# A delta-rule recurrence computed on block-diagonal stationary matrices, with the expert tiles begun earlier

## The chip, the cores and the metric

The kernel runs as one program on one core of a Trainium2 chip. The metric is the device time of one execution in microseconds (us). Its engines are PE (TensorE, matmuls; PEld are its weight loads), DVE (VectorE), ACT (ScalarE), POOL (GpSimd) and SP (SyncE, which here only issues DMAs). Each works through its own queue in order; they wait for each other by semaphores.

## The reference, cut to what matters

Two layers over 2048 tokens of 128 channels. The change lies in the second. Its attention has 4 heads of 32 channels, 8 sequences of 256 tokens, and chunks of 32 tokens, so 8 chunks in a row:

```python
q = l2norm(q); k = l2norm(k); v = v * beta[..., None]; kb = k * beta[..., None]
att = jnp.where(tri, 0.0, -(kb @ jnp.swapaxes(k, -1, -2)))
for i in range(1, chunk):                      # the substitution
    upd = jnp.einsum('bhnj,bhnjk->bhnk', att[..., i, :], att)
    att = att.at[..., i, :i].add(upd[..., :i])
att = att + jnp.eye(chunk)
u = att @ v; w = att @ kb
def step(S, xs):                               # the recurrence over chunks
    q_i, k_i, u_i, w_i = xs
    local = jnp.where(strict, 0.0, q_i @ jnp.swapaxes(k_i, -1, -2))
    u_adj = u_i - w_i @ S
    o_i = q_i @ S + local @ u_adj
    return (S + jnp.swapaxes(k_i, -1, -2) @ u_adj, o_i)
```

Beside it run two FIR filters over v (3 and 31 taps), a gate network on [x, filters, recurrence output], and a mixture of experts: each token goes to 2 of 8 experts (128 to 256 to 128 channels), and the results are added with weights.

## The kernel before, in words

`order_two` writes one list of steps for the second layer, `TWO`; every engine walks through it and does its part of each step, some of them a few places later (`LATE`). Steps that matter: `gr` (products of keys with keys and queries), `sub` 2 to 15 (the substitution of 16x16 blocks, on DVE), `fl`/`fs` (FIR filters on PE from pieces that SP copies, `stack`, L638), `bi` and `bo` (the off-diagonal block, L941 and L951), then for chunk n and half u (4 sequences each) `r0` (w @ S), `r1` (u_adj), `rs` (S) and `ro` (o). Each is sixteen 32x32 products, four heads by four sequences, in `products` (L885), `ro` twice that; DVE or ACT takes the result out of PSUM (L1436, L1444, L1452, L1710). A matmul in f32 is two records in the trace, each with a weight load.

The experts are 39 tiles of 128 sorted tokens: `x1` (SP fetches the weights, L596 and L603, ACT the rows), `h1` (a PE transpose, L716, copied by ACT), `g1` (L1013, then tanh on ACT and two DVE operations, L1550 and L1554), `y1` (L1021, L1022, scaled by DVE, L1144, stored by SP, L623). Weights have four buffers, so `x1` j waits for `g1` j-4. The tiles are merged into the list between two steps that PLAN['ffn'] names, by the weights of PLAN['weights']. The gate network comes in four parts of two chunks: `ga` (a DVE transpose of the recurrence's output), `ht`, `hid` (L878 and L988), `lg`, `pr`, `cb`, `nm`, and at the end `fin`. `back1` gathers the experts' results (POOL) and adds them (DVE).

## Time and profile before

| what | value |
|---|---|
| three runs | 678.43, 678.68 and 673.98 us, median 678.43 |
| profiled execution | 673.98 us, its span 673.9 us |
| PE busy | 519.5 us (77%) |
| DVE busy | 453.6 us (67%) |
| ACT, POOL busy | 206.2 us (31%), 181.0 us (27%) |

The span is the time from the first instruction to the last in that execution.  Times of stretches below are from the span's start.

### The profile page before, as it was taken

How to read it: one execution, taken by the hardware profiler on the slowest of the kernel's cores; microseconds unless marked ns; L12 is line 12 of the kernel's file. 1: busy time of each engine (PE TensorE's matmuls, PEld its weight loads, DVE VectorE, ACT ScalarE, POOL GpSimd, SP SyncE). 2: the span in 40 equal slices, each digit the busy share in tenths (PEclk: the TensorE clock that was granted, in tenths of full speed). 3: DMA queues.
4: the chain of work that ended last, by engine and by line, in shares of the span. 5: the costliest groups of instructions: out<-in, count | busy, mean ns of one | idle time of the engine just before them, and what ended most of it. 6: DMA issues, size and time to landing. Idle time of an engine off the chain costs nothing.

```text
span 673.9 us, 17842 instructions
## 1 busy us (share of the span) xinstructions
PE 519.5 (77%) x7491; PEld 356.3 (53%) x7491; DVE 453.6 (67%) x927; ACT 206.2 (31%) x369; POOL 181.0 (27%) x147
## 2 busy tenths in 40 slices
...
GB/s 227 156 152 164 55 55 115 72 95 62 155 56 105 61 121 115 9 13 44 16 5 64 60 133 18 112 98 15 132 182 172 186 174 155 136 37 38 62 36 31
DMA packets 79183, 62.26 MB, mean 92 GB/s; under 512 B 10080, under 2 KB 72320, under 8 KB 79104
## 3 DMA queue, kind: packets, MB, share of 16 engines
...
## 4 chain that ended last, share of the span: by engine, by line
PE 46%; DVE 18%; issue 11%; SPq 5%; ACT 4%; DMA 3%; POOL 2%; another core or an unknown queue 0%; DVEq 0%; ACTq 0%; POOLq 0%
PE ps L898 6%; PE ps L846 5%; PE ps L1013 4%; DVE small L1207 3%; DMA BIG<-in_wd 3%; SPq L638 3%; DVE small L1170 3%; DVE BIG L1175 3%; PE ps L854 2%; PE ps L914 2%; PE ps L885 2%; PE ps L744 2%; PE ps L797 2%; PE ps L932 2%; PE ps L1021 2%
## 5 line engine op out<-in xcount | busy, mean ns | idle before, releaser
L1798 POOL TENSOR_TENSOR BIG<-BIG,small 128x2048 f32<-128x2048 f32 x14 | 51.5, 3685 | 190.2 <-DVE small L1183 190.2
L1780 POOL DMA_INDIRECT xs<-BIG,small x48 | 54.5, 1135 | 38.3 <-DVE small L1098 24.3
L1835 POOL TENSOR_TENSOR BIG<-BIG 128x512 f32<-128x512 f32 x4 | 4.8, 1210 | 161.8 <-DVE BIG L1501 161.8
L1013 PE MATMUL ps<-BIG 128*128 128x128 f32 x312 | 44.9, 289 | 3.0 <-DVE BIG L1144 1.9
L846 PEld LDWEIGHTS ps<-BIG 128*128 128x128 f32 x368 | 44.7, 192 | 3.4
L846 PE MATMUL ps<-BIG 128*128 128x128 f32 x368 | 44.7, 275 | 0.0
L898 PE MATMUL ps<-XT,BIG 128*128 128x512 f32 x96 | 44.1, 618 | 0.0
L1170 DVE TENSOR_REDUCE small<-ps 128x64 f32<-128x1024 f32 x32 | 39.0, 1218 | 7.2 <-PE ps L744 7.2
L1787 POOL DMA_INDIRECT BIG<-ys,small x32 | 31.8, 994 | 41.3 <-PE ps L885 26.9
L1013 PEld LDWEIGHTS ps<-BIG 128*128 128x128 f32 x312 | 40.4, 202 | 4.2 <-ACT BIG L1583 3.1
L1207 DVE TENSOR_REDUCE small<-ps 128x8 f32<-128x1024 f32 x32 | 37.7, 1217 | 7.0 <-PE ps L775 5.5
L1639 ACT ACTIVATE BIG<-ps 128x1024 f32<-128x1024 f32 x32 | 31.0, 1020 | 34.1 <-PE ps L797 30.9
L1175 DVE TENSOR_TENSOR BIG<-ps,small 128x1024 f32<-128x1024 f32 x32 | 39.2, 1225 | 1.1
L1743 ACT ACTIVATE BIG<-ps 128x256 f32<-128x256 f32 x39 | 14.9, 383 | 75.2 <-PE ps L1013 75.2
L1181 DVE TENSOR_REDUCE small<-BIG 128x128 f32<-128x2048 f32 x16 | 36.3, 2271 | 0.0
L1144 DVE TENSOR_SCALAR BIG<-ps 128x128 f32<-128x128 f32 x62 | 17.7, 285 | 27.4 <-PE ps L1022 16.1
L1550 DVE SCALAR_TENSOR_TENSOR BIG<-BIG,ps 128x256 f32<-128x256 f32 x39 | 16.3, 417 | 28.0 <-ACT BIG L1743 28.0
L914 PE MATMUL ps<-BIG 128*32 128x512 f32 x256 | 29.9, 619 | 5.4 <-DMA BIG<-BIG 5.4
L1615 ACT ACTIVATE BIG<-BIG 128x1024 f32<-128x1024 f32 x32 | 32.2, 1051 | 3.0 <-DVE BIG L1175 3.0
L1035 DVE STREAM_TRANSPOSE BIG<-BIG 128x512 f32<-128x512 f32 (+2 forms) x25 | 27.2, 1105 | 8.6 <-issue 3.7
L898 PEld LDWEIGHTS ps<-XT,BIG 128*128 128x128 f32 x96 | 18.8, 198 | 23.6 <-issue 23.6
L885 PE MATMUL ps<-KV,BIG 32*32 32x32 f32 x1408 | 22.7, 195 | 9.3 <-issue 6.8
...
## 6 DMA issues: line engine op xcount, KB each, us to landing
...
BIG<-in_wg SPq DMA_DIRECT2D x39, 128.0 KB, 2.2
BIG<-in_wu SPq DMA_DIRECT2D x39, 128.0 KB, 2.3
BIG<-in_wd SPq DMA_DIRECT2D x39, 128.0 KB, 2.5
...
```

The costliest lines, as they stand in the source:

```text
L846: t = e.matmul(bank(step)[:, i:i + 128], WT[j % NWT][:, o + i:o + i + 128], XsT[j % 2], start=False, stop=(i == 384))
L885: t = e.matmul(bank(step)[r, 32 * b:32 * b + 32], c4(lhs)[r, 4 * u + b, n, :], rhs[r, 4 * u + b, :], start=(k == 0), stop=(k == len(parts) ...
L898: t = e.matmul(bank(s)[:, :], WC[:, v, j, :], XT[:, 2 * c:2 * c + 2, j:j + 256], start=(j == 0), stop=(j == 3))
L914: t = e.matmul(bank(s[:2])[32 * i:32 * i + 32, :], LG[:, i, g, :], x, start=(g == 0), stop=(g == 7))
L1013: t = e.matmul(bank(s)[:, i:i + 128], WT[(NTL[0] + j) % NWT][:, i:i + 128], XsT[(NTL[0] + j) % 2], start=True, stop=True)
L1170: own.after(e.tensor_reduce(MX[v], x, AX, ALU.max))
L1175: e.tensor_tensor(o, x, bc_last(MX[v], 16), ALU.subtract).then_inc(s_empty(step), 1)
L1181: own.after(e.tensor_reduce(zz[i], P[n % 3].rearrange("p (l r) -> p l r", r=16), AX, ALU.add))
L1207: e.tensor_reduce(M16[i][:, 8 * v:8 * v + 8], unit(step).rearrange("p (h s) -> p h s", s=128), AX, ALU.max).then_inc(s_empty(step), 1)
L1615: e.activation(p, p, ACT.Exp).then_inc(exp_done, 1)
L1780: e.indirect_dma_start(XSd[L], bass.IndirectOffsetOnAxis(ap=posi[:, 16 * k + n:16 * k + n + 1], axis=0), xn[:, n, :], None).then_inc(d_sca ...
L1798: e.tensor_tensor(v, v, bc_last(zz[i], 16), ALU.mult).then_inc(p_ready, 1)
```

## The change

The recurrence now keeps R, U and S transposed and as block-diagonal 128x128 matrices, one for each sequence (`Rd`, `Ud`, `Sd`), with one 32x32 block for each head; their other parts are cleared once by POOL. A product of all four heads is one matmul with such a matrix as the stationary operand and 32 or 64 columns moving. After each product DVE turns the result back into diagonal blocks by four transposes of 32 partitions (`turned`). The new state and the output come out of the same product (`rs` has 64 columns a sequence); a new step `sp` clears that bank with a product of zeros and adds S and q @ S into it. `ro` goes. `r0` also adds the values times beta by a product with the identity; those are now made in channel order by POOL from a tanh that ACT takes from the beta banks. The output arrives in channel order, so that `hid` reads it without the DVE transpose `ga`, which is still there for `cb`. A group of `gr` now holds one chunk of all sequences. The tiles are merged in from `sub` 10 on, no longer from `bi` 6 on.

```diff
 PLAN = {'fir': (('gr', 7), ('dout',)),
- 'ffn': (('bi', 6), ('ro', 5, 1)),
- 'gates': (23, 42, 48),
+ 'ffn': (('sub', 10), ('rs', 5, 1)),
+ 'gates': (21, 40, 46),
  'width': (19, 15, 14),
  'lags': (5, 3, 2),
- 'weights': {'gr': 0.05, 'sub': 0.85, 'bi': 0.65, 'bo': 1.1, 'r0': 1.25, 'r1': 1.1, 'rs': 0.5, 'ro': 0.5},
+ 'weights': {'gr': 0.05, 'sub': 0.85, 'bi': 0.65, 'bo': 1.1, 'r0': 1.25, 'r1': 1.1, 'rs': 1.0},
  'lags0': (4, 3, 2),
- 'back': ('ro', 5, 1),
+ 'back': ('rs', 5, 1),
  'ahead': ('r1', 7, 0),
  'ffn0': (('lmm', 1, 0), ('bucket', 7))}
...
-rec = [(k, n, u) for n in range(8) for k in ("r0", "r1", "rs", "ro") for u in range(2) if (k, n) != ("rs", 7)]
+rec = [(k, n, u) for n in range(8) for k in ("r0", "sp", "r1", "rs") for u in range(2) if n or k != "sp"]
...
-elif s[0] in ("bo", "r1") or (s[0] == "r0" and s[1]):
-    psum.plan(s, (3, 7)[wide % 2])
-    wide += 1
+elif s[0] == "rs":
+    psum.plan(s, (3, 7)[s[2]])
 elif s[0] == "fl" and s[2] == 0:
     psum.plan(s[:2], (3, 7)[s[1] % 2])
...
 SG = take(128).rearrange("p (i n) -> p i n", i=4)
+b128 = lambda a: a.rearrange("p (b x) -> p b x", b=4)
+Rd, Ud = ([b128(WT[2 * k + u][:, 512:1024]) for u in range(2)] for k in range(2))
+Sd = [b128(KV1[:, 128:640]), b128(take(512))]
...
-def products(step, u, parts, n):
-    for b in range(4):
-        for h in range(4):
-            r = slice(32 * h, 32 * h + 32)
-            for k, (lhs, rhs) in enumerate(parts):
-                t = e.matmul(bank(step)[r, 32 * b:32 * b + 32], c4(lhs)[r, 4 * u + b, n, :], rhs[r, 4 * u + b, :],
-                             start=(k == 0), stop=(k == len(parts) - 1))
-    t.then_inc(s_full(step), 1)
+def both(x, y):
+    return bass.AP(x.tensor, x.offset, [list(x.ap[0]), [y.offset - x.offset, 2], [1, 32]])
...
     elif k == "r0":
         _, n, u = s
+        w.wait_ge(vbt_ready, 2)
+        w.wait_all(psum.free(s))
+        t = e.matmul(bank(s)[:, 0:128], ident[:, :], fv(VbT)[:, 4 * u:4 * u + 4, 32 * n:32 * n + 32], start=True, stop=(n == 0))
         if n:
-            w.wait_ge(psum.empty(("rs", n - 1, u)))
-            w.wait_all(psum.free(s))
-            products(s, u, [(kbT, St[n % 2])], n)
+            w.wait_ge(s_turned[u], n)
+            for b in range(4):
+                t = e.matmul(bank(s)[:, 32 * b:32 * b + 32], Sd[u][:, b, :], c4(kbT)[:, 4 * u + b, n, :], start=False, stop=(b == 3))
+        t.then_inc(s_full(s), 1)
+    elif k == "sp":
+        _, n, u = s
+        w.wait_ge(irep_ready, 1)
+        w.wait_ge(zeros_ready, 7)
+        w.wait_all(psum.free(("rs", n, u)))
+        w.wait_ge(s_turned[u], n)
+        full = bank(("rs", n, u))[:, 0:256].rearrange("p (b x) -> p b x", b=4)
+        e.matmul(bank(("rs", n, u))[:, 0:256], onesb[:, :], blank, start=True, stop=False)
+        for b in range(4):
+            e.matmul(full[:, b, :], Sd[u][:, b, :], both(Irep[:, 0:32], c4(qnT)[:, 4 * u + b, n, :]), start=False, stop=False)
     elif k == "r1":
         _, n, u = s
-        if n:
-            w.wait_ge(psum.empty(("r0", n, u)))
-        else:
-            w.wait_ge(r0_ready, u + 1)
-            for g in (6, 7):
-                w.wait_ge(psum.empty(("bo", g)))
-        w.wait_all(psum.free(s))
-        products(s, u, [(TT, Rr)], n)
+        w.wait_ge(psum.empty(("r0", n, u)))
+        w.wait_ge(psum.empty(("bo", n)))
+        w.wait_all(psum.free(s))
+        for b in range(4):
+            t = e.matmul(bank(s)[:, 32 * b:32 * b + 32], Rd[u][:, b, :], n8(TT)[:, n, 4 * u + b, :], start=True, stop=True)
+        t.then_inc(s_full(s), 1)
     elif k == "rs":
         _, n, u = s
         w.wait_ge(psum.empty(("r1", n, u)))
-        w.wait_all(psum.free(s))
-        products(s, u, [(KNh, Ut[n % 2])], n)
-    elif k == "ro":
-        _, n, u = s
-        w.wait_ge(psum.empty(("r1", n, u)))
-        if n:
-            w.wait_ge(psum.empty(("rs", n - 1, u)))
-        w.wait_all(psum.free(s))
-        products(s, u, ([(qnT, St[n % 2])] if n else []) + [(LT, Ut[n % 2])], n)
+        if n == 0:
+            w.wait_all(psum.free(s))
+        for b in range(4):
+            kn, lt = c4(KNh)[:, 4 * u + b, n, :], n8(LT)[:, n, 4 * u + b, :]
+            t = e.matmul(bank(s)[:, 64 * b:64 * b + 64], Ud[u][:, b, :], both(kn, lt), start=(n == 0), stop=(n == 0 or b == 3))
+        t.then_inc(s_full(s), 1)
...
-        w.wait_ge(gather_ready, m + 1)
-        e.matmul(bank(s)[:, :], wf1[:, 3, 128 * j:128 * j + 128], part(DELf, m), start=False, stop=True).then_inc(s_full(s), 1)
+        for n in (2 * m, 2 * m + 1):
+            for u in range(2):
+                w.wait_ge(psum.empty(("rs", n, u)))
+        e.matmul(bank(s)[:, :], wf1[:, 3, 128 * j:128 * j + 128], part(OT, m), start=False, stop=True).then_inc(s_full(s), 1)
...
+def turned(dst, src):
+    for h in range(4):
+        r = slice(32 * h, 32 * h + 32)
+        t = e.transpose(dst[r, :, 32 * h:32 * h + 32], src[r, :, :])
+    return t
...
-            to_heads(TMP[:, 512 * c:512 * c + 512], bank(step)[:, :]).then_inc(s_empty(step), 1)
+            to_heads(TMP[:, 512 * c:512 * c + 512], bank(step)[:, :]).then_inc(beta_heads, 1)
...
     elif k == "r0":
         _, n, u = s
-        bs4 = slice(4 * u, 4 * u + 4)
-        w.wait_ge(vb_ready, 1)
+        w.wait_ge(psum.full(s))
+        w.wait_ge(zeros_ready, 7)
         if n:
-            w.wait_ge(psum.full(s))
-            e.tensor_tensor(Rr[:, bs4, :], c4(VBh)[:, bs4, n, :], b4(bank(s)[:, 0:128]), ALU.subtract).then_inc(s_empty(s), 1)
-        else:
-            e.tensor_copy(Rr[:, bs4, :], c4(VBh)[:, bs4, n, :]).then_inc(r0_ready, 1)
+            w.wait_ge(psum.full(("r1", n - 1, u)))
+        turned(Rd[u], fours(s, 32)).then_inc(s_empty(s), 1)
     elif k == "r1":
         _, n, u = s
         w.wait_ge(psum.full(s))
-        if n >= 2:
-            w.wait_ge(psum.full(("ro", n - 2, u)))
-        e.tensor_copy(Ut[n % 2][:, 4 * u:4 * u + 4, :], b4(bank(s)[:, 0:128])).then_inc(s_empty(s), 1)
-    elif k == "rs":
+        if n:
+            w.wait_ge(psum.full(("rs", n - 1, u)))
+        turned(Ud[u], fours(s, 32)).then_inc(s_empty(s), 1)
+    elif k == "rs" and s[1] < 7:
         _, n, u = s
-        old, new = (x[:, 4 * u:4 * u + 4, :] for x in (St[n % 2], St[(n + 1) % 2]))
-        w.wait_ge(psum.full(s))
-        if n:
-            w.wait_ge(psum.full(("ro", n - 1, u)))
-            w.wait_ge(psum.empty(("rs", n - 1, u)))
-            e.tensor_tensor(new, old, b4(bank(s)[:, 0:128]), ALU.add).then_inc(s_empty(s), 1)
-        else:
-            e.tensor_copy(new, b4(bank(s)[:, 0:128])).then_inc(s_empty(s), 1)
+        w.wait_ge(psum.full(s))
+        turned(Sd[u], fours(s, 64)).then_inc(s_turned[u], 1)
...
-        w.wait_ge(psum.empty(("beta", 3)))
-        w.wait_ge(psum.empty(("beta", 2)))
-        w.wait_ge(psum.empty(("beta", 1)))
-        e.activation(be, v3(TMP)[:, :, 0], ACT.Tanh, scale=0.5).then_inc(beta_tanh, 1)
+        for c in range(4):
+            step = ("beta", c)
+            w.wait_ge(beta_heads, c + 1)
+            if c == 3:
+                e.activation(be, v3(TMP)[:, :, 0], ACT.Tanh, scale=0.5).then_inc(beta_tanh, 1)
+            e.activation(BT[:, 512 * c:512 * c + 512], bank(step)[:, :], ACT.Tanh, scale=0.5).then_inc(s_empty(step), 1)
     elif k == "bi":
         g = s[1]
...
         w.wait_ge(psum.full(s))
-        for g in (6, 7):
-            w.wait_ge(psum.empty(("bo", g)))
-        e.activation(c4(DEL)[:, 4 * u:4 * u + 4, n, :], b4(bank(s)[:, 0:128]), ACT.Copy).then_inc(s_empty(s), 1)
+        if n < 7:
+            w.wait_ge(s_turned[u], n + 1)
+        w.wait_ge(psum.full(("fs", 3)))
+        e.activation(fv(OT)[:, 4 * u:4 * u + 4, 32 * n:32 * n + 32], fours(s, 64, 32), ACT.Copy).then_inc(s_empty(s), 1)
     elif k == "hid":
         _, m, j = s
...
     elif k == "vh":
-        w.wait_ge(beta_ready, 1)
-        w.wait_ge(vh_ready, 1)
+        for c in range(4):
+            w.wait_ge(psum.empty(("beta", c)))
+            w.wait_ge(psum.empty(("pj", 2, c)))
         w.wait_ge(d_scat[1], SCAT_ALL[1])
-        e.tensor_tensor(v3(VBh), v3(Vh), bc_last(be, 32), ALU.mult).then_inc(vb_ready, 1)
+        e.tensor_scalar(BT, BT, 1.0, 0.5, ALU.add, ALU.mult).then_inc(vbt_ready, 1)
+        w.wait_ge(vbt_ready, 1)
+        e.tensor_tensor(fv(VbT), fv(BT), VP[:, :, 31:287], ALU.mult).then_inc(vbt_ready, 1)
     elif k == "dout":
+        w.wait_ge(ex_ready, 2)
+        w.wait_ge(psum.full(("f0a", NTL[0] - 1)))
+        for x in Rd + Ud + Sd + [blank]:
+            e.memset(x, 0.0).then_inc(zeros_ready, 1)
+        w.wait_ge(filters_ready, 1)
+        e.tensor_copy(Irep, pat).then_inc(irep_ready, 1)
         w.wait_ge(beta_tanh, 1)
         w.wait_ge(ssq_ready, 5)
```

Behind the substitution on PE, before: the last filter (L914, L922) is followed by `bi` and `bo`,

```order
L914 MATMUL ps<-BIG 32x512 x32
L922 MATMUL ps<-BIG 32x512 x4
L941 MATMUL ps<-BIG 32x16 x64
L951 MATMUL ps<-BIG 32x16 x32
L941 MATMUL ps<-BIG 32x16 x32
L951 MATMUL ps<-BIG 32x16 x32
```

and the first tile's product (L1013) comes after most of them:

```order
L951 MATMUL ps<-BIG 32x16 x32
L716 MATMUL ps<-ident,BIG 128x128
L941 MATMUL ps<-BIG 32x16 x32
L1013 MATMUL ps<-BIG 128x128 x4
L716 MATMUL ps<-ident,BIG 128x128
L951 MATMUL ps<-BIG 32x16 x32
```

With the change (L1024 is `g1`, L721 the tile's transpose, L1032 and L1033 `y1`) the last filter has tiles in it, and `bi` comes behind them:

```order
L1024 MATMUL ps<-BIG 128x128 x4
L721 MATMUL ps<-ident,BIG 128x128
L914 MATMUL ps<-BIG 32x512 x16
L1024 MATMUL ps<-BIG 128x128 x4
L721 MATMUL ps<-ident,BIG 128x128
L914 MATMUL ps<-BIG 32x512 x16
L1032 MATMUL ps<-BIG 128x128
L1033 MATMUL ps<-BIG 128x128
L922 MATMUL ps<-BIG 32x512 x4
L941 MATMUL ps<-BIG 32x16 x32
```

Three tile steps stand now where none stood, and twelve `g1` stand ahead of the first recurrence product, where five stood.

In the recurrence on PE, chunk 1, before: units of sixteen small products (L885) between the parts of a tile.

```order
L716 MATMUL ps<-ident,BIG 128x128
L885 MATMUL ps<-BIG 32x32 x16
L1021 MATMUL ps<-BIG 128x128
L1022 MATMUL ps<-BIG 128x128
L1013 MATMUL ps<-BIG 128x128 x4
L716 MATMUL ps<-ident,BIG 128x128
L885 MATMUL ps<-KV,BIG 32x32 x16
L1021 MATMUL ps<-BIG 128x128
```

With the change, `sp` of both halves (L970, L972) and then `r1` (L979):

```order
L970 MATMUL ps<-BIG,onesb 128x256
L972 MATMUL ps<-BIG,KV 128x64 x4
L970 MATMUL ps<-BIG,onesb 128x256
L972 MATMUL ps<-BIG 128x64 x4
L979 MATMUL ps<-BIG 128x32 x4
L1032 MATMUL ps<-BIG 128x128
L1033 MATMUL ps<-BIG 128x128
L1024 MATMUL ps<-BIG 128x128 x4
L721 MATMUL ps<-ident,BIG 128x128
L979 MATMUL ps<-BIG 128x32 x4
```

Each unit is four products, and a tile's `y1` and `g1` stand between the two halves of `r1`.

On DVE in chunks 0 and 1, before: a recurrence step is one operation (L1436) between those of the tiles.

```order
L1550 SCALAR_TENSOR_TENSOR BIG<-BIG,ps 128x256
L1554 TENSOR_TENSOR BIG<-BIG,ps 128x256
L1144 TENSOR_SCALAR BIG<-ps 128x128
L1550 SCALAR_TENSOR_TENSOR BIG<-BIG,ps 128x256
L1554 TENSOR_TENSOR BIG<-BIG,ps 128x256
L1436 TENSOR_TENSOR KV<-BIG,ps 128x128
L1144 TENSOR_SCALAR BIG<-ps 128x128
```

With the change it is four transposes (L1051), with L1557, L1561 and L1161 for the tiles:

```order
L1051 STREAM_TRANSPOSE BIG<-ps 32x4x32 x4
L1557 SCALAR_TENSOR_TENSOR BIG<-BIG,ps 128x256
L1561 TENSOR_TENSOR BIG<-BIG,ps 128x256
L1161 TENSOR_SCALAR BIG<-ps 128x128
L1051 STREAM_TRANSPOSE BIG<-ps 32x4x32 x4
L1557 SCALAR_TENSOR_TENSOR BIG<-BIG,ps 128x256
L1561 TENSOR_TENSOR BIG<-BIG,ps 128x256
```

The places among the tile's operations are about the same; the number of instructions in them is four times as high.

## Rows read from the trace of the kernel before

**Rows 1.** The span's stretches: us, busy of each engine, granted clock, DMA share, GB/s.

```profile
387.00:411.00 24.00, 11.87 (x517) 9.82 (x520) 9.47 (x25) 2.62 (x5) 7.71 (x9) 0.79 0.40 101
411.00:449.00 38.00, 32.58 (x288) 9.10 (x280) 35.03 (x92) 3.85 (x7) 4.49 (x2) 0.96 0.39 97
449.00:478.00 29.00, 18.78 (x999) 16.81 (x999) 3.21 (x9) 4.68 (x14) 0.00 (x0) 0.58 0.10 27
478.00:486.00 8.00, 7.83 (x140) 7.25 (x132) 4.16 (x13) 1.89 (x8) 0.00 (x0) 0.80 0.50 145
486.00:592.00 106.00, 89.22 (x2169) 74.10 (x2164) 57.97 (x168) 31.39 (x89) 2.63 (x2) 1.00 0.57 166
592.00:646.00 54.00, 41.22 (x699) 23.25 (x698) 33.95 (x87) 12.83 (x21) 32.34 (x32) 0.86 0.17 46
```

**Rows 2.** Who waited for whom, 486 to 592: us in total, times, longest.

```profile
PE ps L1021 <- DMA BIG<-in_wd: 11.1, 11, 2.0
```

**Rows 3.** The SP queue in order of time: start, us, line, what, count.

```profile
438.42 1.22 SPq L638 DMA_DIRECT2D BIG<-BIG  x2
440.48 0.34 SPq L596 DMA_DIRECT2D BIG<-in_wg  x1
...
484.81 0.33 SPq L596 DMA_DIRECT2D BIG<-in_wg  x1
...
487.41 0.33 SPq L596 DMA_DIRECT2D BIG<-in_wg  x1
```

**Rows 4.** PE in order of time, 460 to 466, with the idle time before.

```profile
461.37 0.99 PE L951 MATMUL ps<-BIG 32*32 32x16 f32 x59 [1.99 <-issue]
...
465.20 0.98 PE L951 MATMUL ps<-BIG 32*32 32x16 f32 x59 [1.93 <-issue]
```

**Rows 5.** DMA queues from 449 to 478: packets, MB, share of 16 engines.

```profile
q8 instruction: 7, 0.11, 1.8%
```

**Rows 6.** All engines in order of time, 441 to 450.

```profile
441.17 7.08 PE L914 MATMUL ps<-BIG 128*32 128x512 f32 x64 [1.50 <-DMA BIG<-BIG]
...
445.31 2.31 DVE L1035 STREAM_TRANSPOSE BIG<-BIG 128x2048 f32<-128x2048 f32 x1
...
449.04 1.14 PE L941 MATMUL ps<-BIG 16*32 16x16 f32 x112
```

**Rows 7.** The page's DMA issues: count, KB each, median us to landing.

```profile
BIG<-in_wg SPq DMA_DIRECT2D x39, 128.0 KB, 2.2
```

**Rows 8.** PE in order of time, 525 to 528.

```profile
525.84 0.49 PE L1021 MATMUL ps<-BIG 128*128 128x128 f32 x2 [1.99 <-DMA BIG<-in_wd]
...
526.39 1.06 PE L1013 MATMUL ps<-BIG 128*128 128x128 f32 x8
527.37 0.45 PE L885 MATMUL ps<-KV,BIG 32*32 32x32 f32 x32
527.76 0.33 PE L716 MATMUL ps<-ident,BIG 128*128 128x128 f32 x1
```

**Rows 9.** PE in order of time, 16 to 19.

```profile
16.46 1.91 PE L675 MATMUL ps<-BIG,XT 128*128 128x8 f32 x16
18.30 0.95 PE L744 MATMUL ps<-BIG 32*128 32x128 f32 x24
```

**Rows 10.** DVE's groups by form, 380 to 674: count, busy us, mean ns.

```profile
L1035 DVE STREAM_TRANSPOSE BIG<-BIG 128x512 f32<-128x512 f32 x16 | 10.9, 698 | 2.9 <-ACT BIG L1710 2.8
L1035 DVE STREAM_TRANSPOSE BIG<-BIG 128x2048 f32<-128x2048 f32 x3 | 6.9, 2308 | 0.1
...
L1444 DVE COPY KV<-ps 128x128 f32<-128x128 f32 x8 | 2.3, 283 | 1.6 <-remote 1.6
```

**Rows 11.** Who waited for whom, 592 to 646.

```profile
PE ps L885 <- issue: 10.9, 17, 2.0
```

**Rows 12.** PE in order of time, 637 to 648.

```profile
638.52 0.76 PE L885 MATMUL ps<-KV,BIG 32*32 32x32 f32 x32 [1.78 <-DVE KV L1436]
...
647.66 1.22 PE L988 MATMUL ps<-BIG 128*128 128x512 f32 x1 [1.21 <-DVE BIG L1035]
```

More of the change, by code:

```diff
@@ L256, in plan_banks @@
             psum.plan(("rt", 1), *wide.take(at[s], at[("rt", 1, 3)], 1)[0])
-    ring, wide, expert = 0, 0, 0
+    ring, expert = 0, 0
     for s in two:
@@ L401, in build @@
         WC = Vh[:, 0:1536].rearrange("p (w k n) -> p w k n", w=3, k=4)
-        VBh = take(2048)
-        XN1 = VBh.rearrange("p (n d) -> p n d", n=NT)
-        KQT = take(4096)
+        VbT = take(2048)
+        XN1 = VbT.rearrange("p (n d) -> p n d", n=NT)
+        Irep, KQT = take(32), take(4096)
         KNh = take(2048)
@@ L451, in fv, with n8, fours @@
             return a.rearrange("p (b t) -> p b t", b=8)
-        def b4(a):
-            return a.rearrange("p (b k) -> p b k", b=4)
+        def n8(a):
+            return a.rearrange("p (n b k) -> p n b k", n=8, b=8)
+        def fours(step, width, o=0):
+            return bank(step)[:, 0:4 * width].rearrange("p (b x) -> p b x", b=4)[:, :, o:o + 32]
         def bc_last(ap, n):
@@ L903, in _ @@
                         w.wait_all(psum.free(step))
-                        e.matmul(bank(step)[:, :], wb1, XT[:, 2 * c:2 * c + 2, 3:259], start=True, stop=True).then_inc(s_full(step), 1)
+                        e.matmul(bank(step)[:, :], wbr, XT[:, 2 * c:2 * c + 2, 3:259], start=True, stop=True).then_inc(s_full(step), 1)
                 elif k == "fl":
```

48 lines of the change are left out of this document (24 added, 24 removed).

## The prediction

> **What bounds the kernel now.** I read four views, in this order. First the stretches [rows 1], cut where the work changes: 387 to 411 us the products of keys with themselves (`gr`), 411 to 449 the substitution on DVE with the FIR filters on PE, 449 to 478 the block products `bi` and `bo`, 486 to 592 the expert tiles with chunks 0 to 5 of the recurrence, 592 to 646 chunks 6 and 7 with the gates and the gathers, 646 to 674 the last gate. The reader is to see that PE is 84% busy in the 106 us of the long stretch (89.2 of 106), that the granted clock is 1.00 there, and that PE is only 65% busy from 449 to 478, at a clock of 0.58.
>
> Second, what PE waits for in the long stretch: 11.1 of its 16.8 idle us are waits for the third weight matrix, `in_wd` [rows 2]. Third, the SP queue that issues it [rows 3]: the last piece for the FIR filters goes out by 439.6, the first expert weights at 440.5, and a tile takes SP 2.60 us even with nothing to wait for (484.81 to 487.41). Thirty-four tiles in 106 us are 3.1 us each, so SP paces this stretch, with PE close behind. Fourth, 449 to 478: bursts of 128 matmul records with PE idle for 2 us ahead of each, and the releaser is "issue", no semaphore [rows 4]. From one burst to the next (461.37 to 465.20) are 3.83 us, and in them 128 matmuls and as many weight loads, 256 instructions: 15 ns each. The instruction queue moved 7 packets and 0.11 MB in these 29 us, 16 KB a packet [rows 5]. I read this as PE waiting for its own code.
>
> The Trainium skill, page "Runtime: NRT & Kernel Launch", section "Instruction fetch mechanics", says that code comes in 16 KiB blocks of 256 instructions, and that crossing a block costs little and is mostly hidden. The block agrees with [rows 5]; "mostly hidden" doesn't agree with the 2 us of [rows 4]. By the page the stretch with `bi` and `bo` would be 3.5 us shorter than in the sum below.
>
> **Tiles earlier.** The tiles now begin behind `sub` 10, but on SP all 64 filter pieces still stand ahead of `x1` 0, so the first weights are still issued at 440.5 [rows 3]. What moves is PE: the first tile's product stood behind `bi` 7, now it stands ahead of the last filter, which started at 441.2 [rows 6]. Weights land 2.2 us after issue [rows 7], with two issues 2.9 behind 440.5, so PE starts tile 0 at about 443.4, and then come 1.9 us of tiles 0 and 1, their transposes and `y1` 0 (0.8), and the last filter (7.1 + 0.9): `bi` 0 at 454.1 in place of 449.0 [rows 6]. DVE has the matrix ready at 447.6 [rows 6], so the filters hide that.
>
> From there to the first recurrence product PE has 1024 records of `bi`/`bo` and ten tiles of 13 records, 2308 instructions with the weight loads. At 15.0 ns that is 34.5 us. PE's own work would be 12.8 to 15.9 us for the small products and 17 us for the tiles (below), 30 to 33 us: it hides under the delivery. So the recurrence begins at 488.6 where it began at 485.6: **+3.0**, but twelve tiles are done there instead of five. If the delivery were free it would be 0. If it slows down when tile transfers run, as in 387 to 411, where 1024 instructions (`gr`: 256 products of two records) took 24 us at a DMA share of 0.40, with PE idle for 12 of them [rows 1], it is 23 ns each, 53 us, +21.5. I take 15 ns, because the hardware transfers of the tiles at a share of 0.50 (478 to 486) lost nothing, while 387 to 411 also had the scatter of POOL.
>
> **The recurrence on PE.** A tile on PE, start to start without the recurrence unit: 0.55 for `y1` (525.84 to 526.39), 0.98 for `g1` (526.39 to 527.37), 0.11 to 0.2 for the transpose: 1.7 us [rows 8]. A unit of the old recurrence, sixteen 32x32 products in 32 records, takes 0.39 us (527.37 to 527.76) [rows 8]. The new one has four products with a full 128x128 stationary operand, two records each. The trace has this with 8 columns moving: 16 records in 1.84 us, 16.46 to 18.30 at full clock, 0.115 each [rows 9]. The columns that move (32 or 64) don't matter then, the weights do. `r0` is 10 records, `sp` 9, `r1` and `rs` 8 each: 35 for each half chunk, 18 in chunk 0. In chunks 0 to 5 that is 10 x 35 + 2 x 18 = 386 records x 0.115 = 44.4 us; before it was 56 units x 0.39 = 21.8. **+22.6**. The bounds are 0.110 (the 0.1 us that a first result takes left out) and 0.1225 (`g1`'s 0.98 over 8): +20.7 to +25.5. Seven tiles fewer take off 7 x 1.7: **-11.9**.
>
> **What that does to the waits.** A tile's share of the stretch becomes (106 - 11.9 + 22.6) / 27 = 4.3 us, over SP's 2.6, and SP has been ahead since 440: the waits for `in_wd` go, **-11.1** (bounds -11.1 and -6, if the four weight buffers keep part). New waits: each result of the recurrence is now turned into the diagonal blocks by four DVE transposes of 32x128. The rows give 2308 ns for 2048 elements and 698 for 512, so 1.05 ns an element and 161 ns fixed: 295 ns for 128, **1.2 us** a turn if the four don't overlap, against 0.28 for the copy or addition that they replace [rows 10]. Bounds: 1.0 (if they overlap a little) and 1.4. DVE's load in the stretch goes from 58.0 to 58.0 - 7 x 1.1 - 34 x 0.28 + 34 x 1.2 = 81.6 us of some 109. It isn't the bound, but a turn lies between each product and the next of its half. In the order (front part) PE has 2.4 to 3.7 us of other work there, the turn with its semaphores 1.6: covered, but for what DVE has just begun. ACT now holds its queue at each `rs` copy till the turn is over, and with it the next tile's copy. I put 0.1 us on each of 34 turns, **+3.5**, bounds 0 and +20 (0.6 each).
>
> The Trainium skill, page "VectorE: DVE Perf Modes", section "Two Vector instructions with no wait between them", says that an instruction whose first input or whose output starts in another group of 32 partitions than the one before is held until all before it are done. The four transposes walk through the four groups, so none may overlap. No row here shows it; it speaks for 1.2 us over 1.0.
>
> Long stretch: 106 - 11.9 + 22.6 - 11.1 + 3.5 = 109.1, **+3.1**. It ends at 597.7 instead of 592.
>
> **The end.** From 592 on the old small products lose 10.9 us of PE to "issue" [rows 11], beside gathers; 540 records in place of 2368 end that. PE is 76% busy there and DVE 63% (34.0 of 54) [rows 1], and the gates and gathers lie on DVE's queue. Eight turns before the last chunk's `r1` add 8 x 0.92 = 7.4 us to it; I let 4.7 us of it fall into its 20 idle us. Net +2.7. The very last step gains: from the last `r1` product at 638.5 to `hid` on PE at 647.66 were 9.1 us, with stalls and a DVE transpose in between [rows 12]. Now: 0.7 (longer turn of `r0`), two `r1` units 1.8, turn with semaphores 1.4, `rs` 0.9, ACT's copy 0.5; `hid` reads the result without a transpose: 5.3, so -3.6. **-0.9** in all, bounds -5 and +6.
>
> **Small ones.** The four beta banks are now given back by ACT's tanh (0.6 us) instead of by DVE: one wait ahead of `pj` 0 0, **+0.6**. POOL's product with beta, its clears and the widened beta weights lie between 397 and 411 on an engine with nothing else to do, and ACT's first filter copy at 418 is the first that asks for them: 0. If that cover went, it would be a few us of the filters, which themselves wait for SP. The signs folded into existing DVE instructions: 0. The chunk order of `gr`: 0.
>
> **The sum.** 0.6 + 3.0 + 3.1 - 0.9 = +5.8 us on 673.9, 679.7. The profiled execution took 673.98, the lowest of three; the median is 678.43, 4.45 above. I take the difference to the median: **684 us**.
>
> **Rivals.**
> Faster, 670 us: delivery hides under PE's work at its lower end (30 us for 34.5: -4.5), the turns are all covered (-3.5), records at 0.110 (-1.9), and the end gains its bound (-4.1), as PE no longer stalls and the gates start earlier: 684 - 14. For it: SP's pace, the old limit, is gone for certain. Against: PE's own work grows by 10.7 us in a stretch where it was 84% busy.
> Slower, 702 us: code delivery under transfers at 23 ns an instruction, +21.5 in place of +3.0. It decides from 16 ns on, where the sum passes 1%. For it 387 to 411, against it 478 to 486.
> Slower, 700 us: the turns lie on the path, 0.6 us each on 34 (+20 in place of +3.5): DVE in order has begun a tile's pair of 0.42 us each when the product lands. Against: DVE is 25% idle.
> The tiles don't come earlier after all, since another wait ahead of `h1` 0 holds them: then the tiles are not spread, and the long stretch keeps 34: 106 + 22.6 - 11.1 + 3.5 = 121, with the 3 us of the filters saved, 693.
>
> **Chances.** Forecast, 678.5 to 685: 0.37. Faster rival: 0.28. Slower by delivery 0.13, by the turns 0.17, tiles not early 0.05. 1% (6.8 us) is about what a measurement of this kernel tells from no change. Faster by over 1%: 0.27; within 1%: 0.38; slower: 0.35, to which the upper edge of the forecast belongs. The range from 664 to 704 takes in both sides' rivals and leaves out a fifth at the most.
>
> **What would show it.** First `g1` near 443, `bi` 0 near 454, first `r0` near 489 with "issue" still ahead of bursts; PE over 90% busy to 597 with no wait for `in_wd`; turns of 1.2 us; a full-stationary record at 0.115; no "issue" in the recurrence behind 597. It is wrong if the record is far from 0.115, if a turn costs under 0.8 or over 1.5, or if PE waits for DVE or ACT at `r1`, `rs` or `g1` for more than 5 us in sum.

## The result and the profile after

The changed kernel took 695.50 us (median of four runs, 687.33 to 705.76) against 678.04 before (four runs), a ratio of 1.024, interval 1.018 to 1.030. A second group of six runs (`e9_changed_again` below) gave 1.029, interval 1.024 to 1.034. The slowest of the four runs (705.76, at a granted clock of 0.865 where the others have 0.888 to 0.899) counts in the median and not in the ratio. The time lies in my range, but on the side that I had thought less likely than no change. The profiled execution of the changed kernel took 694.55 us with a span of 692.5 where I had forecast 679.7.

The first layer, which the change doesn't touch, ends up to 10 us earlier or later from one execution to the next: the first filter product (L914) starts between 405.4 and 415.4 us in the profiles below. So all spans are counted from there. "First bi" is the first product of L941, "first rec" the first product of the recurrence (L957 in the new one, L885 in the old).

| kernel | first filter product at | to first bi | to first rec | to last tile | to the end | sum | ratio to before |
|---|---|---|---|---|---|---|---|
| before | 410.6 | 38.5 | 36.6 | 105.9 | 82.4 | 263.3 | |
| changed | 411.3 | 47.9 | 38.9 | 104.6 | 89.9 | 281.2 | 1.024 |
| e9 changed again | 413.3 | 47.5 | 40.8 | 105.5 | 90.5 | 284.3 | 1.029 |
| e1 tiles from bi 6 | 415.0 | 37.9 | 32.8 | 121.8 | 89.0 | 281.6 | 1.036 |
| e6 tiles from dout | 405.4 | 38.3 | 36.5 | 112.6 | 91.3 | 278.7 | 1.016 |
| e3 weights first | 413.1 | 45.3 | 39.0 | 104.9 | 91.3 | 280.4 | 1.029 |
| e8 half of bi, bo | 415.4 | 47.8 | 23.3 | 110.2 | 89.5 | 270.7 | 1.009 |
| e10 r1 twice | 411.6 | 46.8 | 39.0 | 113.0 | 91.2 | 290.0 | 1.052 |
| e4 turn in one | 410.5 | 48.3 | 35.7 | 97.0 | 81.6 | 262.6 | 1.007 |
| e7 turn in one, chunks 6, 7 | 413.4 | 48.4 | 37.5 | 105.9 | 84.0 | 275.8 | 1.013 |
| e12 dout and turn in one | 408.9 | 38.4 | 33.7 | 104.5 | 81.9 | 258.5 | 0.995 |
| e2 old recurrence, sub 10 | 414.1 | 48.4 | 41.5 | 89.4 | 81.7 | 261.0 | 0.996 |
| e5 old recurrence, dout | 410.4 | 38.8 | 37.8 | 95.6 | 82.0 | 254.3 | 0.978 |
| e11 the same, ending early | 412.4 | 38.4 | 44.3 | 85.1 | 94.1 | 261.9 | 0.996 |

The changed kernel loses 9.4 us up to the first `bi`, 2.3 from there to the first recurrence product (by then with twelve `g1` done, not five), gains 1.3 in the long stretch, and loses 7.5 behind the last tile.

The four stretches of the changed kernel (us, busy of PE, PEld, DVE, ACT, POOL with counts, granted clock, DMA share, GB/s), for [rows 1]:

```profile
411.30:459.10 47.80, 38.48 (x315) 12.11 (x311) 36.72 (x97) 5.74 (x13) 0.00 (x0) 0.93 0.38 101
459.10:498.00 38.90, 36.41 (x1150) 32.55 (x1151) 12.08 (x35) 7.82 (x26) 0.00 (x0) 0.74 0.41 118
498.00:602.60 104.60, 95.87 (x759) 88.51 (x758) 84.11 (x254) 27.26 (x77) 2.10 (x2) 0.98 0.45 131
602.60:692.50 89.90, 60.75 (x241) 41.81 (x239) 60.77 (x156) 19.70 (x31) 38.44 (x38) 0.73 0.13 36
```

The reader is to see that PE is busy 36.4 of 38.9 us in the second stretch, at a granted clock of 0.74, and that DVE's load in the third is 84.1 us (58.0 in [rows 1]). What PE waited for in the changed kernel, 436 to 500 and then 498 to 603 (us in total, times, longest), for [rows 2]:

```profile
PE ps L1024 <- DMA BIG<-in_wu: 3.1, 1, 3.1
PE ps L941 <- DVE BIG L1046: 2.4, 1, 2.4
PE ps L951 <- issue: 2.4, 3, 1.3
...
PE ps L1032 <- DVE BIG L1561: 5.1, 6, 2.3
PE ps L988 <- DVE BIG L1051: 1.5, 1, 1.5
PE ps L1024 <- ACT BIG L1590: 1.2, 3, 0.5
```

The waits for `in_wd` are gone; DVE's take their place. The front of the second layer, PE in order of time, for [rows 6]:

```profile
439.76 1.04 PE L922 MATMUL ps<-BIG 128*32 128x512 f32 x8
443.86 1.51 PE L1024 MATMUL ps<-BIG 128*128 128x128 f32 x8 [3.06 <-DMA BIG<-in_wu]
445.16 0.42 PE L721 MATMUL ps<-ident,BIG 128*128 128x128 f32 x1
445.51 4.78 PE L914 MATMUL ps<-BIG 128*32 128x512 f32 x32
...
455.63 1.07 PE L922 MATMUL ps<-BIG 128*32 128x512 f32 x8
459.15 0.72 PE L941 MATMUL ps<-BIG 16*32 16x16 f32 x64 [2.45 <-DVE BIG L1046]
```

and DVE at the same time:

```profile
438.09 0.22 DVE L1432 TENSOR_TENSOR BIG<-BIG,small 128x56 f32<-128x56 f32 x1
445.83 0.42 DVE L1557 SCALAR_TENSOR_TENSOR BIG<-BIG,ps 128x256 f32<-128x256 f32 x1 [7.52 <-ACT BIG L1754]
446.28 0.42 DVE L1561 TENSOR_TENSOR BIG<-BIG,ps 128x256 f32<-128x256 f32 x1
446.62 1.98 DVE L1427 TENSOR_TENSOR BIG<-BIG 128x225 f32<-128x225 f32 x4
```

The tile's pair (L1557, L1561) stands inside the substitution on DVE's queue. Tile 0's product waits on PE for its weights until 443.9, so the substitution (L1427, L1432) stands still for 7.5 us, and later for 1.9 more. Its matrix is ready at 459.1 (447.6 before [rows 6]), and PE, done with the filters at 456.7, waits for it.

In the recurrence, PE in order of time, for [rows 8] and [rows 9]:

```profile
514.14 0.27 PE L970 MATMUL ps<-BIG,onesb 128*128 128x256 bf16 x1
514.25 1.00 PE L972 MATMUL ps<-BIG,KV 128*128 128x64 f32 x8
515.09 0.27 PE L970 MATMUL ps<-BIG,onesb 128*128 128x256 bf16 x1
515.20 1.00 PE L972 MATMUL ps<-BIG 128*128 128x64 f32 x8
516.03 1.03 PE L979 MATMUL ps<-BIG 128*128 128x32 f32 x8
```

`sp`, nine records, takes 0.95 us from start to start (514.14 to 515.09). With [rows 9] I had 0.115 a record; it is 0.105, for 32 and for 64 columns. A turn, by the groups of DVE, for [rows 10]:

```profile
L1051 DVE STREAM_TRANSPOSE BIG<-ps 32x128 f32<-32x128 f32 x156 | 48.4, 310 | 18.7 <-PE ps L961 8.3 <-PE ps L988 5.2 <-PE ps L979 2.5
```

Four of 310 ns, 1.29 us a turn where the timeline shows one whole, so none overlaps another. (Seven more turns write into the tile named KV and stand in a group of their own, x28. So there are 46 turns, where the expectation of e4 counts 39.)

### The profile page after: what moved, and what is told of

Same layout as the page of the kernel before. It is cut to its first block, busy times and chain, and to the rows that moved or that the text cites. A ratio compares the mean times of both kernels' runs of the same rounds, so it can differ in the third digit from the quotient of the medians.

```text
span 692.5 us, 14317 instructions
## 1 busy us (share of the span) xinstructions
PE 551.4 (80%) x5649; PEld 394.5 (57%) x5649; DVE 497.1 (72%) x1065; ACT 207.7 (30%) x373; POOL 186.9 (27%) x157
## 4 chain that ended last, share of the span: by engine, by line
PE 50%; DVE 22%; issue 9%; ACT 4%; SPq 3%; POOL 2%; DMA 1%; another core or an unknown queue 0%; DVEq 0%; ACTq 0%; POOLq 0%
PE ps L897 6%; PE ps L1024 5%; PE ps L851 4%; DVE small L1224 3%; SPq L643 3%; DVE small L1187 3%; PE ps L883 3%; DVE BIG L1192 2%; PE ps L859 2%; DVE BIG L1051 2%; PE ps L749 2%; PE ps L802 2%; PE ps L932 2%; PE ps L914 2%; PE ps L1032 2%
## 5 line engine op out<-in xcount | busy, mean ns | idle before, releaser
L1791 POOL DMA_INDIRECT xs<-BIG,small x48 | 55.7, 1160 | 38.3 <-DVE small L1115 24.3
L1051 DVE STREAM_TRANSPOSE BIG<-ps 32x128 f32<-32x128 f32 x156 | 48.4, 310 | 18.7 <-PE ps L961 8.3
L1024 PE MATMUL ps<-BIG 128*128 128x128 f32 x312 | 48.4, 304 | 4.3 <-DMA BIG<-in_wu 3.1
L851 PEld LDWEIGHTS ps<-BIG 128*128 128x128 f32 x368 | 44.7, 192 | 3.4
L1024 PEld LDWEIGHTS ps<-BIG 128*128 128x128 f32 x312 | 42.7, 212 | 6.7 <-issue 4.8
L851 PE MATMUL ps<-BIG 128*128 128x128 f32 x368 | 44.7, 275 | 0.0
L1224 DVE TENSOR_REDUCE small<-ps 128x8 f32<-128x1024 f32 x32 | 37.7, 1218 | 7.0 <-PE ps L780 5.5
L1557 DVE SCALAR_TENSOR_TENSOR BIG<-BIG,ps 128x256 f32<-128x256 f32 x39 | 16.4, 420 | 29.6 <-ACT BIG L1754 29.0
L914 PE MATMUL ps<-BIG 128*32 128x512 f32 x256 | 31.5, 641 | 3.9 <-DMA BIG<-BIG 3.9
L1161 DVE TENSOR_SCALAR BIG<-ps 128x128 f32<-128x128 f32 x62 | 17.7, 285 | 19.5 <-PE ps L1033 10.6
```

Source lines behind the costliest of these rows:

```text
L851: t = e.matmul(bank(step)[:, i:i + 128], WT[j % NWT][:, o + i:o + i + 128], XsT[j % 2], start=False, stop=(i == 384))
L914: t = e.matmul(bank(s[:2])[32 * i:32 * i + 32, :], LG[:, i, g, :], x, start=(g == 0), stop=(g == 7))
L1024: t = e.matmul(bank(s)[:, i:i + 128], WT[(NTL[0] + j) % NWT][:, i:i + 128], XsT[(NTL[0] + j) % 2], start=True, stop=True)
L1051: t = e.transpose(dst[r, :, 32 * h:32 * h + 32], src[r, :, :])
L1224: e.tensor_reduce(M16[i][:, 8 * v:8 * v + 8], unit(step).rearrange("p (h s) -> p h s", s=128), AX, ALU.max).then_inc(s_empty(step), 1)
L1791: e.indirect_dma_start(XSd[L], bass.IndirectOffsetOnAxis(ap=posi[:, 16 * k + n:16 * k + n + 1], axis=0), xn[:, n, :], None).then_inc(d_sca ...
```

## Experiments

**e1, e6: where the tiles begin, new recurrence.**

```diff
- 'ffn': (('sub', 10), ('rs', 5, 1)),
+ 'ffn': (('bi', 6), ('rs', 5, 1)),      # e1
+ 'ffn': (('dout',), ('rs', 5, 1)),      # e6
```

> The changed kernel with the tiles merged in from bi 6 on again, as before the change; the block-diagonal recurrence stays. Theory A (PE is short of time from 444 to the last tile in the changed kernel, so that work done early only moves; what the early start costs is the filters' and substitution's end, 459.2 instead of 449.0, and what it gives back is seven tiles fewer later, 7 x 1.7): substitution ends near 448, first r0 near 486 with five tiles done, last tile near 486 + 104.4 + 11.9 = 602, span 692, within 3 us of the changed kernel. Theory B (the early start is what makes the change slower: 12.4 us at the first r0 are lost outright): 680 to 683. Theory C (the tiles early were a gain that hides a bigger loss in the recurrence): over 697.

> The same edit on the changed kernel: tiles from dout on, block-diagonal recurrence as it is. Theory A (what the start in the substitution costs is the first bi at 459 in place of 449; the two tiles more behind it cost 1.7 us each): first r0 near 488, last tile near 596, span 686. Theory B (as from bi on: starting later only moves work behind 498, where PE is full): 692 to 697.

e1's sum is 281.6, the changed kernel's 281.2: theory A. (Its order has three tiles ahead of the first `r0`, not the five that I wrote; nine more behind it at 1.7 us on 104.6 are 120, measured 121.8.) Its timed ratio of 1.036 (1.033 to 1.040) is above the changed kernel's two; whether it is slower by some us more, the profiles don't show. e6 gets the first `bi` back (38.3 for 47.9), but of these 9.6 us only 2.5 are left at the end: the long stretch takes 112.6, 8.0 more for two tiles more. Its ratio, 1.016 (1.007 to 1.025), isn't clear of the changed kernel's, and 2.5 us is no more than two profiles of one kernel differ by (e9). Neither theory's number held. B's reason, work that moves into a stretch where PE is full, gives part of the 8.0: PE is busy 4.7 us longer (100.5 for 95.9), the other 3.3 are idle time. Most of that is a single wait:

```profile
570.48 0.28 ACT L1721 ACTIVATE BIG<-ps 128x128 f32<-128x128 f32 x1 [5.00 <-DVE BIG L1051]
...
570.65 0.27 ACT L1590 ACTIVATE BIG<-ps 128x128 f32<-128x128 f32 x1
...
570.98 2.07 PE L1024 MATMUL ps<-BIG 128*128 128x128 f32 x8 [5.29 <-ACT BIG L1590]
```

ACT's copy of the recurrence's output (L1721) waits for a turn that stands behind a gate and a tile's pair on DVE, the next tile's copy (L1590) stands behind it on ACT's queue, and PE waits for that one. The prediction names this path without a price of its own. In the changed kernel no wait for L1590 is longer than 0.5 us; e12 has one of 3.3.

**e3: the first weights earlier.** On SP's queue:

```diff
+ first = [("x1", 0), ("x1", 1), ("x1", 2)]
+ sp2 = [s for s in sp2 if s not in first]
+ at = sp2.index(("stack", 2, 0))
+ sp2[at:at] = first
```

> The changed kernel with one edit: SP issues the weights of tiles 0, 1 and 2 ahead of the filter pieces of the third quarter, some 15 us earlier; all else in its place. Theory A (DVE stood 7.5 and 1.9 us inside the substitution because tile 0's product waited for its weights until 443.9): no wait for in_wu, the substitution's matrix is ready near 451 in place of 459, the first bi near 453 to 454, span 5 us less, 687. Theory B (the place of the tiles' operations in DVE's and ACT's queues holds the substitution, whatever the weights do): ready near 457, span 690 to 693. Price in either case: the last filter pieces go out 2.6 us later.

280.4, no gain (ratio 1.029, 1.021 to 1.036). Weights went out at 406.7, but the filter pieces behind them came later, and PE:

```profile
433.67 8.03 PE L919 MATMUL ps<-BIG 128*32 128x512 f32 x48 [3.91 <-DMA BIG<-BIG]
...
444.60 1.16 PE L1029 MATMUL ps<-BIG 128*128 128x128 f32 x8
```

Tile 0's product stands behind the third quarter of the filters on PE's queue, and that quarter now waited 3.9 us for its pieces. DVE's halt in the substitution was 6.3 us instead of 7.5. So the wait moved from one of SP's transfers to another; the test didn't part weights from place in the queues, and where the tiles' operations stand is told by e6.

**e8: what sets the stretch of `bi` and `bo`.** `for c in range(0, 8, 2)` in both steps.

> The changed kernel with half of the products of bi and bo left out (512 of 1024 records; those of every second block), so that the block matrix is not the reference's. What sets the 38.9 us from the first bi to the first recurrence product? Theory A, code delivery at 15 ns an instruction: 1024 instructions fewer, 15.4 us less, first r0 near 483. Theory B, PE itself at its low granted clock (units of 64 records at 1.05 us, g1 at 2.08): 16 half units fewer, 6 to 8 us less, first r0 near 491, g1 still at 2.08 in the middle of the stretch. Theory C, PE itself, and the low clock is brought about by the small products: g1 at 1.06 throughout, first r0 near 485 with no wait named issue. In all of them half of the gain shows in the span.

23.3 us for 38.9, 15.6 less. By the time alone A and C can't be told apart; the rows do it. In the changed kernel, a window inside the stretch and PE in order of time some ten us into it:

```profile
464.00:470.00 6.00, 6.00 (x145) 5.37 (x146) 1.39 (x4) 0.92 (x3) 0.00 (x0) 0.50 0.51 146
...
469.18 2.08 PE L1024 MATMUL ps<-BIG 128*128 128x128 f32 x8
471.04 0.42 PE L721 MATMUL ps<-ident,BIG 128*128 128x128 f32 x1
471.39 1.05 PE L941 MATMUL ps<-BIG 16*32 16x16 f32 x64
```

and e8, some eight us in, and its whole stretch:

```profile
471.39 1.06 PE L1024 MATMUL ps<-BIG 128*128 128x128 f32 x8
472.38 0.44 PE L951 MATMUL ps<-BIG 32*32 32x16 f32 x32
...
463.10:486.40 23.30, 22.72 (x638) 20.21 (x639) 11.55 (x36) 7.56 (x26) 0.00 (x0) 1.00 0.63 173
```

In e8 PE is busy 22.7 of 23.3 us at a granted clock of 1.00 (2.4 GHz), with no wait for "issue". In the changed kernel it is busy 36.4 of 38.9 at 0.74, and from 464 to 475 without a gap at 0.50 (1.2 GHz): the same `g1` takes 2.08 instead of 1.06. So PE itself sets the stretch, as in theory C. Of the 15.6 us, 512 records at 0.72 / 64 are 5.8, PE's idle time fell by 1.9 (2.5 to 0.6), and the 7.9 that are left I put down to the clock.

That the small products bring the low clock about is not shown. For it: the six executions that have this stretch unchanged (the changed kernel, e3, e4, e7, e9, e10) took 35.7 to 40.8 us for it at a mean clock of 0.71 to 0.86, all with some time at 0.50, and e8 had none. Against it: in e8 itself PE was granted 0.50 later, busy almost without a gap with tiles and the recurrence alone, and no unit of `bi` or `bo` among them:

```profile
568.50:591.50 23.00, 22.46 (x106) 22.26 (x106) 17.77 (x46) 6.54 (x16) 0.00 (x0) 0.50 0.23 66
```

That is also where part of the gain went: the long stretch of e8 took 5.6 us more than the changed kernel's at a clock of 0.89 for 0.98, and two thirds of the 15.6 us (10.5) reached the end.

**e4, e7, e12: the turns.** One transpose of 128 partitions for each turn; e7 does it for chunks 6 and 7 alone, e12 has also the tiles from dout.

```diff
 def turned(dst, src):
-    for h in range(4):
-        r = slice(32 * h, 32 * h + 32)
-        t = e.transpose(dst[r, :, 32 * h:32 * h + 32], src[r, :, :])
-    return t
+    return e.transpose(dst[:, :, 0:32], src)
```

> The changed kernel with every turn made by one DVE transpose of 128 partitions instead of four of 32; the blocks then don't land on the diagonal, so the recurrence's values are others. It takes 3 x 0.32 us off each of 39 turns, 37 us of DVE. Theory A (turns are covered up to the last tile, but in the last 90 us DVE's queue is the bound, where 13 turns stand ahead of gathers' additions and gates): the stretch to the last tile changes by 2 us or less, the end by 7 to 10, span 682 to 685. Theory B (turns are covered everywhere): 690 to 692. Theory C (turns also pace the recurrence among the tiles): 675 or less.

> The changed kernel with the turns of chunks 6 and 7 alone (ten turns, behind the last tile) made by one DVE transpose of 128 partitions, so that the blocks of these chunks don't land on the diagonal and the values of these two chunks are others. Theory A (DVE's queue is the bound between the last tile and the last r1, and each turn adds its 1.0 us to the time): 9 to 10 us less than the changed kernel, span 683. Theory B (the end is paced by the round trips of gathers and additions, and the turns fall between them): 2 us less or nothing, 690 or more. The stretch up to the last tile stays as it is.

> The changed kernel with both edits: tiles from dout on, and every turn made by one DVE transpose of 128 partitions, so that the blocks don't land on the diagonal and the recurrence's values are others. Beside it stand, from the first filter product to the end: 278.7 us with the first edit alone, and 254.3 for the old recurrence with the same start of the tiles. Theory A (two costs that add: the turns some 16 us, the full-stationary products on PE the other 9): 261 to 265 us, the stretch to the last tile near 105, ratio to the kernel before 0.99 to 1.00. Theory B (with short turns the products are covered): 254 to 257, ratio 0.98. Theory C (PE alone bounds it, and short turns give little when no tile stands in the substitution): 270 or more.

e4: 18.6 us less than the changed kernel, 7.6 of them in the long stretch, 8.3 behind it, 3.2 from `bi` on, where no turn is (the clock there is 0.86 for 0.74, chance as far as the runs tell). By the timed ratios it is 1.007 (1.002 to 1.011) against 1.024 and 1.029, 11 to 15 us. Theory A is right about the end, C about the tiles: the turns cost in both. e7: 5.9 us less behind the last tile than the changed kernel (84.0 for 89.9), nothing ahead of it; between A and B. Not all that e4 gains at the end is time on DVE. The last two steps of the chain on PE, `rs` and `hid`, in the changed kernel and then in e4:

```profile
662.51 3.67 PE L988 MATMUL ps<-BIG 128*128 128x64 f32 x16 [0.49 <-DVE BIG L1051]
666.64 3.49 PE L999 MATMUL ps<-BIG 128*128 128x512 f32 x4 [0.46 <-ACT BIG L1721]
...
644.63 1.98 PE L988 MATMUL ps<-BIG 128*128 128x64 f32 x16
647.07 1.96 PE L999 MATMUL ps<-BIG 128*128 128x512 f32 x4 [0.46 <-ACT BIG L1718]
```

The granted clock is 0.50 there in the changed kernel and 1.00 in e4, which is some 3 us of the 8.3. e7 has the first of the two short (1.98) and not the second (3.46). Whether short turns lead to the higher clock there isn't shown. e12 against e6, which has the same tile start:

```profile
481.00:585.50 104.50, 99.07 (x785) 93.06 (x784) 53.24 (x154) 29.18 (x81) 2.11 (x2) 0.95 0.49 141
585.50:667.40 81.90, 55.58 (x241) 38.62 (x239) 50.21 (x123) 19.66 (x31) 39.94 (x38) 0.79 0.15 40
```

```profile
480.20:592.80 112.60, 100.53 (x785) 93.28 (x784) 86.70 (x259) 28.54 (x81) 2.11 (x2) 0.95 0.46 130
592.80:684.10 91.30, 60.85 (x241) 41.05 (x239) 60.77 (x156) 19.67 (x31) 38.47 (x38) 0.73 0.14 36
```

(e12 first, then e6.) DVE's busy time behind the last tile falls by 10.6 us, the stretch by 9.4 (`hid` alone is 1.8 shorter by the clock, 1.95 for 3.75); in e4 it is 8.3 for 10.5, in e7 5.9 for 9.8. So there a turn is paid with 60 to 90% of itself. Among the tiles it falls by 33.5 and the stretch by 8.1: a turn costs a quarter of itself. The sum, 258.5, lies between theory A's 261 and B's 257, the ratio, 0.995 (0.989 to 1.000), in A's range. Of the 24.4 us between e6 and e5, 17.5 are the turns (8.1 and 9.4), 2.8 lie from `bi` to the first recurrence product, where no turn is, and 4.2 remain between e12 and e5. In the long stretch alone e12 is 8.9 over e5, with one tile more in it, by where the mark lies. So the turns are the larger cost by far, and the full-stationary products are dear only by some 4 to 7 us; this splits it, but the smaller part is hardly above the 3 us that two profiles of one kernel differ by, and 2 to 3 us of the turns' part are the clock at the end.

**e10: `r1` twice.** `for again in range(2 if n < 6 else 1)` around its matmul.

> The changed kernel with the four products of r1 issued twice in chunks 0 to 5; the second pass writes the same values again, so nothing of the result changes. It adds 12 units of eight records, 12 x 0.92 = 11.0 us of PE work, and nothing on DVE. Theory A (PE is the bound from the first recurrence product to the last tile, so that the full-stationary products are what the long stretch pays for): 9 to 11 us more in that stretch, 114 to 116. Theory B (the turns on DVE pace it, PE has slack beside them): 4 us more or less.

The long stretch takes 113.0 for 104.6, 8.4 more for some 11 us of PE (7.5 more than in e9); timed it is 1.052 (1.044 to 1.060), 16 to 19 us over the changed kernel, more than the profile has. The profiled execution was the fastest of its four (703.68 us, the median is 709.59), which is some 6 us of that; why the others are longer stays open. Just under A's 9 and far from B's 4: PE is the bound in most of it. The changed kernel's own rows split it:

```profile
498.00:570.00 72.00, 70.39 (x571) 64.74 (x569) 55.98 (x171) 16.42 (x53) 0.00 (x0) 1.00 0.54 156
570.00:602.60 32.60, 25.48 (x191) 23.77 (x191) 28.13 (x83) 10.83 (x24) 2.10 (x2) 0.93 0.26 75
```

To 570 PE is busy 98% of the time; from 570 on 78%, and DVE 86%, and there lie 4.9 us of the waits for L1561 and all of those for L1051.

**e2, e5, e11: the old recurrence with other tile places.** `'ffn': (('sub', 10), ('ro', 5, 1))`, `(('dout',), ('ro', 5, 1))`, and `(('dout',), ('ro', 4, 1))` with `'back': ('ro', 4, 1)`.

> The kernel before with one edit: the tiles are merged in from sub 10 on. Old recurrence of 32x32 products. Theory A (a later first recurrence product, near 498 with twelve tiles done, but with seven tiles fewer and no waits for in_wd behind it: 106 - 11.9 - 11.1 = 83 us for the stretch): last tile near 581, span about 663, 11 us under the kernel before. Theory B (the chain of the recurrence with its stalls sets the old stretch, not SP and PE, so that the lost 12 us come back at most as the seven tiles): 673 to 676. Theory C (the early start costs and gives nothing back): 685.

> The kernel before with one edit: the tiles are merged in from dout on, the step that ends the substitution, so none of their operations stands in it on any engine; ten tiles stand ahead of the first r0. Theory A (the early start from sub 10 gained behind the first recurrence product what it lost ahead of it, 13 us at the first bi by waits inside filters and substitution; without that loss the gain stays): first bi near 449, first product near 490, then the 89.4 us that the old recurrence took with tiles early plus two tiles more, last tile near 583, span 665. Theory B (work only moves, the last tile ends near 591 wherever the tiles start): 671 to 675.

> The kernel before with the tiles merged in from dout on, and ending already ahead of the last step of chunk 4 (ro 4 1), where the gathers begin too; the old recurrence. A try to go below the version with the tiles from dout alone. Theory A (chunk 5's products, some 4 us of PE, then fall into idle time of PE behind the last tile, and the gathers start earlier): first filter product to end 250 to 252 us where that version has 254.3, ratio 0.97. Theory B (the gathers and gates pace the end, DVE's queue being 68% busy there, and a chunk more in it is paid in full): 254 to 257, ratio 0.98.

e2: 0.996 (0.992 to 1.000), theory B's time by another way: the long stretch did shrink to 89.4, and the 48.4 us to the first `bi` and 41.5 behind it took that back. (Its profiled execution took 676.95 us with a median of 673.05, so its stretches may be a few us too long.) e5: **0.978, interval 0.970 to 0.985, 665.65 us**, the best of all kernels here, 254.3 as theory A had it: the first `bi` on time, tiles among `bi` and `bo` (PE busy 32.8 of 37.7 us there, 26.2 of 36.6 in the kernel before), and 95.6 behind. e11 lost what e5 had gained: the stretch with the tiles shrank to 85.1, but `bi` to the first product grew to 44.3 and the end to 94.1, and 0.996 is all that stays. The direction is theory B's, the 261.9 us are more than its 254 to 257.

**e9: the changed kernel again.**

> The changed kernel once more, unedited, beside the others of this group and with more rounds, since the effects to be told apart are about 1%. Expected: a ratio of 1.02 to 1.03 to the kernel before; counted from the first filter product to the end 281 us as in the first profile (263 in the kernel before), and of that 48 us to the first bi, 39 to the first recurrence product, 105 to the last tile and 90 behind it, each within 2 us.

As expected but for 3 us of the sum, which is what two profiles of one kernel may differ by.

## Why the prediction was only right in its range

- **First bi: +5.1, here 459.2 where I had 454.1.** I wrote "DVE has the matrix ready at 447.6 [rows 6], so the filters hide that". The step that failed: I moved the tiles on PE's and SP's queues and not on DVE's. PE's wait for the weights until 443.9 I had nearly (443.4), but not that DVE's substitution stands behind that wait. PE's own part was short too: two tiles and `y1` 0 at a lower clock just after the wait (the next 32 records of L914 took 4.78 us, later ones 3.64).
- **The stretch of bi and bo: 38.9 for 34.5.** The instructions' delivery is not what sets it once tiles stand among them: mechanism wrong. 36.4 of 38.9 us are PE at 0.74, "issue" is 2.4. The term that failed is PE's own work, 30 to 33 us in my sum, with the ten tiles at the 1.7 us that they take at a clock of 1.00. The six executions with this stretch have 35.7 to 40.8 us, with 2.4 to 4.0 of "issue". The rival by code delivery at 23 ns fell with it (e8). For the 2 us ahead of each burst in [rows 4], delivery remains my reading; no run here tests it. e1 has 10.2 us of "issue" there; e5 fills that time with tiles.
- **The long stretch: 104.6 for 109.1.** Right in kind: tiles paced by PE, no wait for `in_wd`. The record was mis-sized, 0.105 for 0.115 and below my bound of 0.110; 386 records are 3.9 us less. The turns at +3.5 were too low: 7.6 (e4) and 8.1 (e12). But the record alone makes up most of the -4.5, so something took back what the turns cost beyond 3.5: my sum leaves PE 9.2 us of idle time (16.8 - 11.1 + 3.5), and there are 8.7, so about as many us of the other waits went. That the stretch came out so near is in part luck.
- **The end: +7.5 for -0.9.** The largest error. "I let 4.7 us of it fall into its 20 idle us": the 20 idle us of DVE [rows 1] lie at the ends, not in the middle. From 612 to 639 DVE was busy 25.0 of 27.0 us in the kernel before:

```profile
612.00:639.00 27.00, 22.07 (x326) 12.88 (x327) 24.96 (x56) 7.85 (x13) 19.09 (x19) 0.83 0.16 43
```

  so that most of each turn put in there is added to the time (8.3 us in e4, 9.4 in e12, the clock's 2 to 3 included). PE waits there for DVE 5.8 us at `r0` and 4.2 at `rs`, where the kernel before waited 3.0 us for DVE in all, the last product left out in both. That PE's 10.9 us of "issue" [rows 11] went gave nothing: with short turns e12 takes 81.9 us behind the last tile, e5 with the old products 82.0. "540 records in place of 2368" was misread too: 2368 are the records of the old recurrence in all eight chunks, 640 of them lie behind 592, and the new one has 526 in all. The last chain shrank as said: last `r1` to `hid` 6.5 us (660.16 to 666.64), where 9.1 had been and 5.3 was forecast; in e4, where the clock is 1.00, it is 4.1.
- **The signs.** The record (0.105) isn't far from 0.115 and the turn (1.29 us) lies between 0.8 and 1.5. The third sign of being wrong came: PE's waits for DVE or ACT at `rs` and `g1` are 2.7 us among the tiles and 4.2 behind them, 6.9 in sum and over 5.
- **The rivals.** "The turns lie on the path" (0.17) had the mechanism that did half of the harm, but put it among the tiles only. That starting the tiles early costs as much as it gives stood in none of them, since my sum had the filters as its cover. From `sub` 10 it gives 2.3 us or less with both recurrences (e2, and e1 against the changed kernel), and from dout it gives 9.0 to the old one (e5) and 2.9 to the new one (e6 against e1), no more than two profiles differ by.
- **The Trainium skill.** What its page "VectorE: DVE Perf Modes", section "Two Vector instructions with no wait between them", says of instructions that start in other groups of 32 partitions agrees: four transposes take 1.29 us, one of 128 partitions 0.31, while a transpose that starts in the same group as the operation before it overlaps that one (L1161 lasts 0.29 us from 517.63, and the turn begins at 517.84). For its page "Runtime: NRT & Kernel Launch", section "Instruction fetch mechanics" (mostly hidden): with tiles among the small products 2.4 us of "issue" are left of what was 10.2 in e1. If "issue" is the fetch of code, it was mostly hidden here only when PE had longer instructions between.
